# Gated rows and u turned by VectorE after a return by quarters, with tanh spread over twenty units

**Trace summary.** How to read it: one execution, slowest core, us unless ns; L and a number is a source line. 1 busy time by engine, 2 the same in 40 slices (tenths; PEclk the granted TensorE clock), 3 DMA queues, 4 the chain that set the end, 5 groups by cost and what they waited for, 6 DMA issues and landing times.

```text
span 2198.0 us, 25434 instructions
## 1 busy us (share of the span) xinstructions
PE 2182.2 (99%) x10042; PEld 1768.3 (80%) x10042; DVE 1177.1 (54%) x1605; ACT 439.9 (20%) x618; POOL 718.6 (33%) x597
## 2 busy tenths in 40 slices
PE   8999999999999999999999999999999999999999
PEld 6878888888888888888777787889988888888887
DVE  6331677726666566665765676653432367234233
ACT  3221111211111111100221200112321314121121
POOL 4103002055555555544655355521210453000000
PEclk9999999999999999999999999999999999999999
DMA  7543321456788988784968788853127885013102
GB/s 254 186 131 97 110 85 50 128 199 204 274 284 289 312 294 311 243 265 140 324 230 312 241 296 297 273 178 129 48 78 232 270 284 169 34 35 120 59 35 80
DMA packets 191266, 416.62 MB, mean 190 GB/s; under 512 B 33951, under 2 KB 44772, under 8 KB 191146
## 3 DMA queue, kind: packets, MB, share of 16 engines
q1 hardware_dynamic: 127946, 229.10, 30.8%
q0 software_dynamic: 63200, 185.89, 25.4%
HBM read 352.34 MB, written 103.66 MB: 207 GB/s over the span
## 4 chain that ended last, share of the span: by engine, by line
PE 98%; DVE 1%; DMA 0%; ACT 0%; issue 0%; DVEq 0%; ACTq 0%
PE acc L968 90%; PE acc L963 5%; PE tp L821 1%; PE agg L872 1%; PE misc L857 1%; DVE Wlo L1143 0%; DMA xr<-in_x 0%; PE agg L976 0%; PE acc L976 0%; DVE stats L1155 0%; PE tp L829 0%; PE misc L872 0%; DVE xnb L1170 0%; ACT L1012 0%; DVE aTlo L1148 0%
## 5 line engine op out<-in xcount | busy, mean ns | idle before, releaser
L968 PE MATMUL acc<-Whi,aThi 128*128 128x512 f32 (+1 forms) x2872 | 1138.1, 396 | 2.1 <-DVE Wlo L1143 1.6
L968 PE MATMUL acc<-Whi,aTlo 128*128 128x512 f32 (+1 forms) x2872 | 1131.8, 394 | 0.0
L968 PE MATMUL acc<-Wlo,aThi 128*128 128x512 f32 (+1 forms) x2872 | 1128.3, 393 | 0.0
L968 PEld LDWEIGHTS acc<-Whi,aTlo 128*128 128x128 f32 (+1 forms) x2872 | 532.6, 185 | 133.5
L968 PEld LDWEIGHTS acc<-Wlo,aThi 128*128 128x128 f32 (+1 forms) x2872 | 533.8, 186 | 130.9
L968 PEld LDWEIGHTS acc<-Whi,aThi 128*128 128x128 f32 (+1 forms) x2872 | 532.5, 185 | 132.4 <-DVE Wlo L1143 2.0
L1708 POOL DMA_INDIRECT ring<-y_d,edge x390 | 485.1, 1244 | 428.4 <-DVE U L1339 159.1
L1143 DVE TENSOR_TENSOR Wlo<-Wraw,Whi 128x1024 fp32r<-128x1024 f32 x152 | 186.8, 1232 | 322.3 <-ACT Whi L987 321.9
L999 ACT COPY res<-acc 128x512 f32<-128x512 f32 (+1 forms) x180 | 105.8, 588 | 833.8 <-PE acc L968 810.8
L1339 DVE SCALAR_TENSOR_TENSOR U<-ring,edge,U 128x1024 f32<-128x1024 f32 x180 | 230.3, 1280 | 23.2 <-DMA ring<-y_d,edge 22.8
L1339 DVE SCALAR_TENSOR_TENSOR odd<-ring,edge,odd 128x1024 f32<-128x1024 f32 x170 | 217.5, 1279 | 22.2 <-DMA ring<-y_d,edge 21.8
(11 more groups left out here) (177 smaller groups left out, 1034.8 us busy)
## 6 DMA issues: line engine op xcount, KB each, us to landing
y_d<-res SPq DMA_DIRECT2D x144, 256.0 KB
Wraw<-in_L_gnn_weight SPq DMA_DIRECT2D x64, 512.0 KB, 5.5
Wraw<-in_L_gnn_w_gate SPq DMA_DIRECT2D x16, 512.0 KB, 6.0
ring<-y_d,edge POOLq DMA_INDIRECT x390, 6.3
xr<-in_x SPq DMA_DIRECT2D x9, 512.0 KB, 4.5
xn_d<-xnb SPq DMA_DIRECT2D x9, 512.0 KB, 5.6
xs_d<-xr SPq DMA_DIRECT2D x9, 512.0 KB, 5.6
ur_d<-res SPq DMA_DIRECT2D x18, 256.0 KB
```

The lines of the kernel that those rows point to most:

```text
L968: mm = nc.tensor.matmul(to, a[:, k, rows(i)], b[:, s % 2, k, :], start=start, stop=stop)
```

**Old kernel.**

- median of three runs: 2199.59 us (2199.2 to 2200.19)
- the profiled execution: 2199.8 us, span 2198.0 us
- busy: PE (matmul), PEld (weight load), DVE, ACT, POOL: 2182.2, 1768.3, 1177.1, 439.9, 718.6 us
- chain that ended last, by engine: PE 98%, DVE 1%
- chain, by line: L968 (main matmuls) 90%, L963 (Q's matmuls) 5%, L821 (transposes) 1%
- DMA queue of SyncE (q1): 127,946 packets, 229.10 MB, 30.8% of 16 engines
- time to landing of a 512 KB load: 4.5 us (x), 5.5 and 6.0 us (weights)

**Reference program.**

```python
xn = layernorm(x)
u  = xn @ root + bias + sum over r of mean_r(xn[src]) @ weight[r]        # relational graph sum
z  = concat([u, xn]) @ w_gate + b_gate
h  = tanh(u) * z + xn * (1 - z)
o  = linear attention of xn (q, k, v by Wq, Wk, Wv), gated by sigmoid(xn @ Wg + bg)
x1 = x + h + o @ Wo
n1 = layernorm(x1)                                                       # then an LSTM step per row, zero state
c  = sigmoid(n1 @ W_iT + b_i) * tanh(n1 @ W_cT + b_c)
out = x1 + sigmoid(n1 @ W_oT + b_o) * tanh(c)
```

**Patch.** The ten tiles of o and the ten of u are no longer turned by TensorE. The gated rows are stored to a new DRAM tensor o_d, by three groups of tiles, and loaded back by quarters: quarter a of the features goes to partitions 32a to 32a + 31, with the four blocks of 32 rows side by side, in four transfers per tile (eight for tile 9). u, and xn beside it (tx), are loaded in the same layout. VectorE then turns a tile with one instruction by 32 x 32 blocks into aTraw, which has the place of aTlo; ScalarE makes aThi from it and VectorE aTlo. The resulting order of features is met by reordering the rows of Wo and of the first half of w_gate on the host. tanh(u) is read from the loaded u and written to tp, every second unit from O0's sixth on, so over twenty units; the subtraction tanh(u) - xn moves from GpSimd to VectorE, and is stored by quarters. x1's tiles are still turned by TensorE, and the first x1 turn waits for the last tanh subtraction, since both use tp. The loads of u start earlier, as the turned o tiles allow. Semaphores of three loads (f_in) are merged into c_in.

```diff
-U_AT = [0, 4096, 8192, 12288, 18432, 22528, 26624, 38912, 43008, 47104]
...
+U_AT = [0, 4096, 8192, 12288, 18432, 22528, 26624, 30720, 34816, 38912]
+U_AFTER = [3, 3, 3, 4, 6, 7, 8, 9, 10, 10]
+U_SEMS, TH_SEMS = 6, 2
...
+QUARTER = D // 4
+TAIL = N - 32
...
-TURN_O_AT = {place(Q_, 1, 6 + t): t for t in range(3)}
-TURN_O_AT |= {place(Q_, 1, 10): 3, place(Q_, 1, 11): 4, place(O_, 0, 0): 5}
-TURN_O_AT |= {place(O_, 0, t - 4): t for t in range(6, T)}
+TURN_O_AT = {place(Q_, 1, 9 + t): t for t in range(3)}
+TURN_O_AT |= {place(O_, 0, t - 3): t for t in range(3, 6)}
+TURN_O_AT |= {place(O_, 0, t - 2): t for t in range(6, T)}
+STORE_O_AT = {place(Q_, 1, 6): 0, place(Q_, 1, 10): 1, place(O_, 0, 2): 2}
+
+
+LOAD_U_AT = {place(O_, 0, 2 + 2 * i): i for i in range(4)}
+LOAD_U_AT |= {place(O_, 0, 9): 4}
+LOAD_U_AT |= {place(O_, 1, i): 5 + i for i in range(5)}
...
+        o_d = dram("o_d", [N, D])
...
+        aTraw = at(top[0] - up(4 * K * N), "aTraw", [128, K, N])
...
         def u_turn(q):
-            return turn_at(O_, 1, 2, q)
...
+        def th_at(q):
+            t, odd = divmod(q - place(O_, 0, 5), 2)
+            return t if 0 <= t < T and not odd else None
...
+            def load_quarters(to, of, t, done):
+                for a in range(4):
+                    part = to[32 * a:32 * a + 32, :].rearrange("p (m f) -> p m f", f=QUARTER)
+                    cols = slice(a * QUARTER, (a + 1) * QUARTER)
+                    if t < T - 1:
+                        sp.dma_start(part, blocks(of[rows(t), cols])).then_inc(done, 16)
+                    else:
+                        sp.dma_start(part[:, 0:3, :], blocks(of[t * 128:t * 128 + 96, cols])).then_inc(done, 16)
+                        sp.dma_start(part[:, 3, :], of[TAIL:N, cols]).then_inc(done, 16)
...
+            def store_o(g):
+                sp.wait_ge(gated, reads_to(12 + 4 * g + 3))
+                sp.dma_start(o_d[g * 384:g * 384 + 384, :].rearrange("(t p) n -> p t n", p=128), og[:, 3 * g:3 * g + 3, :]
+                             ).then_inc(rows_st, 16)
+                if g == 2:
+                    sp.dma_start(o_d[rows(T - 1), :], og[0:width(T - 1), T - 1, :]).then_inc(rows_st, 16)
+
+            def load_o(g):
+                sp.wait_ge(rows_st, 16 * (4 if g == 2 else g + 1))
+                if g:
+                    sp.wait_ge(o_turned, 3 * g)
+                for t in group_tiles(g):
+                    load_quarters(og[:, t, :], o_d, t, o_in)
...
             def load_tx(t):
-                if t < 2:
-                    sp.wait_ge(o_lo, T)
-                else:
-                    sp.wait_ge(th_made, t - 1)
-                sp.dma_start(tx[0:width(t), t % 2, :], xn_d[rows(t), :]).then_inc(tx_in[t % 2], 16)
+                if t >= 2:
+                    wait_th_stored(sp, t - 2)
+                load_quarters(tx[:, t % 2, :], xn_d, t, tx_in[t % 2])
 
             def store_th(t):
                 sp.wait_ge(th_made, t + 1)
-                if t >= TH_SEMS:
-                    wait_th_stored(sp, t - TH_SEMS)
-                sp.dma_start(th_d[rows(t), :], uio[t][0:width(t), :]).then_inc(th_st[t % TH_SEMS], 16)
+                done = th_st[t % TH_SEMS]
+                for a in range(4):
+                    part = tx[32 * a:32 * a + 32, t % 2, :].rearrange("p (m f) -> p m f", f=QUARTER)
+                    cols = slice(a * QUARTER, (a + 1) * QUARTER)
+                    if t < T - 1:
+                        sp.dma_start(blocks(th_d[rows(t), cols]), part).then_inc(done, 16)
+                    else:
+                        sp.dma_start(blocks(th_d[t * 128:t * 128 + 96, cols]), part[:, 0:3, :]).then_inc(done, 16)
+                        rest = N - t * 128 - 96
+                        sp.dma_start(th_d[N - rest:N, cols],
+                                     tx[32 * a + 32 - rest:32 * a + 32, t % 2, 3 * QUARTER:4 * QUARTER]).then_inc(done, 16)
 
...
             def load_u(t):
-                sp.wait_ge(o_lo, T)
+                sp.wait_ge(o_turned, U_AFTER[t])
                 if t >= U_SEMS:
-                    sp.wait_ge(u_turned, t - U_SEMS + 1)
-                sp.dma_start(uio[t][0:width(t), :], u_d[rows(t), :]).then_inc(u_in[t % U_SEMS], 16)
+                    sp.wait_ge(u_in[t % U_SEMS], quarters_in(t - U_SEMS, U_SEMS))
+                load_quarters(uio[t], u_d, t, u_in[t % U_SEMS])
...
                     sp.wait_ge(x1_made, n - 2)
                 if n == 0:
-                    for i in range(4):
-                        wait_th_stored(sp, i)
+                    sp.wait_ge(u_turned, 4)
+                    sp.wait_ge(th_tanh, 4)
...
-                    if q == place(O_, 0, 7):
-                        load_u(0)
-                        load_u(1)
+                    if q in STORE_O_AT:
+                        store_o(STORE_O_AT[q])
+                    if q - 1 in STORE_O_AT:
+                        load_o(STORE_O_AT[q - 1])
+                    if q == place(O_, 0, 3):
                         load_tx(0)
-                    if q == place(O_, 0, 8):
-                        load_u(2)
+                    if q == place(O_, 0, 5):
                         load_tx(1)
-                    t = q - place(O_, 0, 6)
-                    if 3 <= t < U_SEMS:
-                        load_u(t)
-                    if U_SEMS <= t - 2 < T:
-                        load_u(t - 2)
-                    t = q - place(O_, 1, 4)
-                    if 0 <= t < T:
-                        store_th(t)
-                        if t + 2 < T:
-                            load_tx(t + 2)
+                    if q in LOAD_U_AT:
+                        load_u(LOAD_U_AT[q])
+                    if th_at(q - 2) is not None:
+                        store_th(th_at(q - 2))
+                    if q > place(O_, 0, 7) and th_at(q + 1) is not None:
+                        load_tx(th_at(q + 1))
...
-            def turn_o(t):
-                pe.wait_ge(gated, reads_to(12 + 4 * min(t // 3, 2) + 3))
-                if t:
-                    pe.wait_ge(o_lo, t)
-                turn_rows(lambda k: og[0:width(t), t, k * 128:(k + 1) * 128], width(t)).then_inc(o_turned, 1)
-
-            def turn_u(t):
-                pe.wait_ge(u_in[t % U_SEMS], 16 * (t // U_SEMS + 1))
-                if t:
-                    pe.wait_ge(u_lo, t)
-                else:
-                    pe.wait_ge(o_lo, T)
-                turn_rows(lambda k: uio[t][0:width(t), k * 128:(k + 1) * 128], width(t)).then_inc(u_turned, 1)
...
-                    pe.wait_ge(u_lo, T)
+                    pe.wait_ge(th_made, T)
...
+            def hi_from_pe(t, turned, count, done):
+                act.wait_ge(turned, count)
+                nc.scalar.copy(aThi[:, :, rows(t)], turned_rows(width(t))).then_inc(done, 1)
+
             def hi_turned(t, turned, count, done):
                 act.wait_ge(turned, count)
-                nc.scalar.copy(aThi[:, :, rows(t)], turned_rows(width(t))).then_inc(done, 1)
+                nc.scalar.copy(aThi[:, :, rows(t)], aTraw[:, :, rows(t)]).then_inc(done, 1)
...
             def tanh_u(t):
-                act.wait_ge(u_turned, t + 1)
-                a = uio[t][0:width(t), :]
-                nc.scalar.activation(a, a, ACT.Tanh).then_inc(th_tanh, 1)
+                act.wait_ge(u_in[t % U_SEMS], quarters_in(t, U_SEMS))
+                if t:
+                    act.wait_ge(th_made, t)
+                nc.scalar.activation(tp[:, :, :].rearrange("p h n -> p (h n)"), uio[t][:, :], ACT.Tanh).then_inc(th_tanh, 1)
...
                 else:
-                    wait_th_stored(act, 7)
+                    act.wait_ge(u_turned, T)
...
-                        t = TURN_O_AT[q]
-                        act.wait_ge(prod, place(Q_, 1, 4 * min(t // 3, 2) + 3) + 1)
-                        hi_turned(t, o_turned, t + 1, o_hi)
+                        hi_turned(TURN_O_AT[q], o_turned, TURN_O_AT[q] + 1, o_hi)
                     if k == 4 and u_turn(q) is not None:
-                        act.wait_ge(prod, place(O_, 1, u_turn(q)) + 1)
                         hi_turned(u_turn(q), u_turned, u_turn(q) + 1, u_hi)
-                        tanh_u(u_turn(q))
+                    if k == 1 and th_at(q) is not None:
+                        tanh_u(th_at(q))
...
-            def lo_turned(t, hi, count, done):
+            def lo_from_pe(t, hi, count, done):
                 dve.wait_ge(hi, count)
                 nc.vector.tensor_tensor(aTlo[:, :, rows(t)], turned_rows(width(t)), aThi[:, :, rows(t)].bitcast(F32),
                                         ALU.subtract).then_inc(done, 1)
+
+            def lo_turned(t, hi, count, done):
+                dve.wait_ge(hi, count)
+                nc.vector.tensor_tensor(aTlo[:, :, rows(t)], aTraw[:, :, rows(t)], aThi[:, :, rows(t)].bitcast(F32),
+                                        ALU.subtract).then_inc(done, 1)
+
+            def turn_quarters(of, t, done):
```

(113 more changed lines are left out.)

**Outcome.** Run time stayed within half a per cent, down by 0.19%.

| | before | after |
|---|---|---|
| median | 2199.95 us (2198.88 to 2201.19, 17 runs) | 2195.19 us (2193.44 to 2199.01, 17 runs) |
| span of the profiled execution | 2198.0 us | 2193.2 us |

The ratio is 0.9981, 95% interval 0.9973 to 0.9988: faster by about 4.8 us, a quarter of the 19 us that were forecast.

A forecast was written before the change was run, and what follows sets the result against it. TensorE was taken to bound the kernel, busy for all 58.00 us of each O stage. 2199.6 us less 20 us of transposes plus 1 us of stalls gave 2180.6, predicted as 2181 us, range 2177 to 2194 us.

The forecast's parts named there:

- 20 us less on TensorE: Both O stages: 160 transposes of o and u leave TensorE; eighteen full tiles and two narrow ones make 20 us.
- about 1 us of stalls: TensorE's waits for data coming back through DRAM: 1 us, taken for the likeliest case.
- tile 6 at its unit with about 2 us to spare: O0: o's seventh tile, back from DRAM, was expected at its unit about 2 us before TensorE needs it.
- each landing at about 5 us: o's last group: two landings of about 5 us, estimated from the page's 4.5 to 6.0 us.
- The return: o's last group comes back from DRAM in 20 transfers, 8.6 us of issuing on the queue.
- A turn was priced at 1.03 us: TensorE: one tile's eight transposes hold the weight loads for 1.03 us, in line with the main matmuls.
- The turn on VectorE: Twenty turns go to VectorE; no row prices one, the nearest operations of the same size take about 1.2 us.
- The prediction's way to a slower kernel: Late transfers in O1 and o's late last group make TensorE wait some 35 us: 2215 us; chance of slower 0.13.
- a queue that falls behind in the second O stage: O1: transfers take about 9.5 of 11.1 us on one queue, costing each of ten tiles another unit's half.
- o's last group late by one unit and more: o's last group costs TensorE one unit and more, units being 5.56 us apart; part of the 35 us wait.
- the likeliest case: The kernel loses 20 us of transposes and gains 1 us of stalls, for 2180.6 us.

**Why the prediction was wrong: o's last group came 10 us late.**

The forecast was 2181 us (2177 to 2194): 20 us less on TensorE, and about 1 us of stalls. Measured were 2195.19 us, 4.8 us below the kernel before: the direction was right, the sum was not.

**The main cause.** TensorE stood 9.9 us in the first O stage in front of the seventh tile of o, and ran the first matmuls behind it at a granted clock of 0.50, which cost 1.5 us more. These 11.4 us of the 17.0 us that the removed transposes were worth went back into one wait. With the last four tiles of o turned by TensorE, without the way through DRAM, tanh begun two units later and the rest of the change left in, that wait was gone and the kernel took 2185.5 us, 13.8 us below the kernel before beside it; the 16 turns that it still saves make 13.7 us. That kernel leaves out the matching order of features for these four tiles, so the last 482 rows of its result are not the reference's; it measures the cause.

**The step that failed: "tile 6 at its unit with about 2 us to spare".** It put the last group's store early in the first O stage and each landing at about 5 us. Three things differed; the late start (5.1 us) and the landing (5.5 us over its estimate) are the large ones.

- The start. The second group's load waited on the queue for the turns of the first group and was issued from 1607.6 us. VectorE took its work in program order: it stood 4.6 us in front of the second group's first turn, with the last attention result behind it, so the store that needs this result went out at 1624.0 us. With that wait, and the third group's like it, replaced by one for the landing of the groups before, the store went out at 1618.9 us, the stall fell from 9.9 to 5.7 us and the kernel took 2190.7 us. The prediction did not follow the semaphores of the load.
- The landing. The 5 us came from loads of 512 KB. The last group's store, 1.97 MB in two transfers, took 10.5 us. Its size is a part of that: with half of its bytes stored early it took 8.4 us, the stall 7.8 us and the kernel 2192.6 us. But the first group's store, 1.57 MB with nothing issued between it and its landing, took only 5.3 us in the same execution, while 1.57 MB of other transfers were issued right behind the last store. What each of these transfers cost it, no run shows. The Trainium skill, page "DMA: Bandwidth & Descriptors", section "Anatomy of one DMA", describes the cost of a transfer (there one issued by GpSimd) as a fixed part of about 2 us and a part that grows with the bytes, 436 GB/s; estimates by that page are 5.6 us for the first group's store and 6.5 us for the last one. The trace agrees for the store that had the queue to itself, 5.3 us; for the one beside other traffic it does not, and the measured 10.5 us is what counts.
- The return. 20 loads were issued in 9.5 us (estimated 8.6, the smallest miss), the last landed 6.9 us after its issue, and turn, weight split and subtraction on VectorE took 3.6 us more, which the prediction's sum does not name.

The group-wide wait for these 20 loads was not all that was late. When each tile had a semaphore of its own, the seventh tile was turned 7.3 us earlier, but the row sums for an eviction, issued behind the same 20 loads, arrived at 1656.9 us; VectorE stood for them, TensorE waited 11.1 us in two pieces, and the kernel took 2196.2 us.

**The size of the gain was too large.** A turn was priced at 1.03 us, the record of its eight weight loads. In the chain of the kernel before, a turn lies between two units for 0.87 us, because its first weight load, at 1687.32 us, runs beside the last matmul ahead of it, which lasts until 1687.71. Twenty turns are 17.0 us, not 20; that is 3 us of the 14 us by which the forecast was off, and the stall most of the rest.

**What held.** TensorE bounds this stretch, and a transpose taken out is time gained wherever nothing comes late: in the second O stage it was busy for 58.00 of 58 us, and without the stall the gain was the turns' own 0.87 us each to within 0.1 us. The turn on VectorE takes 1.24 us, as operations of the same size, 1.2 us, let expect. The prediction's way to a slower kernel had two parts. The larger one, a queue that falls behind in the second O stage, did not come: the DMA share there rose from 0.82 to 0.99, and TensorE did not wait. The smaller one, o's last group late by one unit and more, is what came: 9.9 us are 1.8 units of 5.56 us. So the risk was named, and the likeliest case took it at 1 us.

**What to carry to other kernels.**

A trip through DRAM that takes work from the bounding engine has to be timed as a chain: when the data is ready, the store's landing at its own size and beside what is issued with it, the issue of every load at 0.47 us, the last landing, and the work behind it, against the time at which the consumer arrives. Then look for waits that the new transfers put ahead of others in an in-order engine or queue: here a wait that only guarded a shared count of transfers moved the whole chain by 5 us. Data that is ready just before it is needed was better left on the direct way here: four of twenty turns given back to TensorE took some 9 us off the full change, in a kernel whose last 482 rows still lacked the matching order of features.

**What the runs showed of the hardware.**

The granted clock halved in the stall and came back after the matmuls began again. Windows of the change's kernel (us, PE, PEld, DVE, ACT, POOL busy, PEclk, DMA share, GB/s):

```profile
1644.00:1646.00 2.00, 0.74 (x4) 0.27 (x2) 0.00 (x0) 0.00 (x0) 0.00 (x0) 1.00 1.16 228
1648.00:1650.00 2.00, 0.00 (x0) 0.00 (x0) 0.00 (x0) 0.00 (x0) 0.00 (x0) 0.50 1.13 227
1656.00:1658.00 2.00, 2.00 (x7) 1.53 (x6) 0.79 (x2) 0.00 (x0) 0.00 (x0) 0.62 1.08 314
1658.00:1660.00 2.00, 2.00 (x11) 1.60 (x9) 2.00 (x2) 0.91 (x1) 0.00 (x0) 1.00 1.06 275
```

0.50 is the lower of the two levels, 1.2 GHz, and 1.00 the upper, 2.4 GHz. The Trainium skill, page "TensorE: Matmul & The Clock Gate", Part 1, says that an idle TensorE falls to half its rate; the trace agrees, 0.50 in the stall, at a price of 1.5 us behind a wait of 9.9 us.

The issue of a load of 128 KB took 0.43 us on a free queue, but four of them right behind the last store took 4.56 us:

```profile
1624.51 0.47 SPq L680 DMA_DIRECT2D o_d<-og  x1
1625.03 4.56 SPq L572 DMA_DIRECT2D uio<-u_d  x4
```

The same four loads in the same place took 3.65 us behind a store of half the bytes (half of the last group stored early), and 2.06 us where that store was left out (last four tiles turned by TensorE):

```profile
1624.57 3.65 SPq L573 DMA_DIRECT2D uio<-u_d  x4
```

```profile
1624.24 2.06 SPq L573 DMA_DIRECT2D uio<-u_d  x4
```

So in these three kernels the issue was the slower the more bytes the store ahead of it had, and all that followed in program order came later with it. What held the issue back, no run shows.
